# Two heads' scores in the two halves of the TensorE array, in an attention and mixture-of-experts kernel

**Profiler page.** How to read it: one execution, slowest core, us unless ns; L and a number is a source line. 1 busy time by engine, 2 the same in 40 slices (tenths; PEclk the granted TensorE clock), 3 DMA queues, 4 the chain that set the end, 5 groups by cost and what they waited for, 6 DMA issues and landing times.

```text
span 930.1 us, 18896 instructions
## 1 busy us (share of the span) xinstructions
PE 841.0 (90%) x5074; PEld 523.1 (56%) x5075; DVE 627.4 (67%) x1513; ACT 432.7 (47%) x865; POOL 253.5 (27%) x311
## 2 busy tenths in 40 slices
PE   4876766765999999988999999999999999999997
PEld 2653444433888888875445545555555455555553
DVE  5555555455677777766787777787877777778741
ACT  1222222220333333333466666566665666656664
POOL 3453443441000000000343026053080350620712
PEclk9977978885999999996699999999999999999999
DMA  6376776775433333358554547364655564556410
GB/s 211 114 224 184 216 218 200 221 199 155 111 105 103 102 102 102 102 142 178 105 102 112 97 97 153 69 118 109 137 123 105 99 129 95 116 108 113 92 47 24
DMA packets 88918, 119.45 MB, mean 128 GB/s; under 512 B 10795, under 2 KB 59981, under 8 KB 88781
## 3 DMA queue, kind: packets, MB, share of 16 engines
q1 hardware_dynamic: 82162, 101.71, 44.5%
q0 software_dynamic: 6144, 16.79, 7.4%
q10 hardware_dynamic: 576, 0.52, 0.2%
HBM read 71.75 MB, written 45.09 MB: 126 GB/s over the span
## 4 chain that ended last, share of the span: by engine, by line
PE 73%; DMA 16%; SPq 3%; DVE 3%; ACT 1%; issue 1%; ACTq 1%; POOL 0%; DVEq 0%; POOLq 0%
PE st_ps L720 19%; PE o_ps L732 16%; PE s_ps L677 16%; DMA qk_scr<-qk_lo 14%; PE s_ps L634 13%; PE misc L627 3%; PE st_ps L661 2%; PE misc L619 2%; SPq L354 1%; DVE qk_lo L924 1%; ACT qk_hi L807 1%; DMA stack<-stack 1%; PE o_ps L692 1%; PE misc L692 1%; PE st_ps L583 1%
## 5 line engine op out<-in xcount | busy, mean ns | idle before, releaser
L1096 DVE TENSOR_REDUCE nmax<-s_ps 128x1 f32<-128x512 f32 x512 | 337.3, 686 | 99.7 <-PE s_ps L634 97.5
L876 ACT ACTIVATE probs<-st_ps 128x512 f32<-128x512 f32 x512 | 289.9, 597 | 182.5 <-PE st_ps L720 181.2
L720 PE MATMUL st_ps<-stack 98*128 98x512 f32 x512 | 245.6, 483 | 2.6 <-DMA stack<-stack 2.0
L634 PE MATMUL s_ps<-stack 96*128 96x512 f32 x512 | 209.9, 421 | 10.5 <-DVE qk_lo L924 10.4
L720 PEld LDWEIGHTS st_ps<-stack 98*128 98x128 f32 x512 | 98.6, 193 | 123.9 <-ACT probs L876 96.5
L732 PE MATMUL o_ps<-probs,v_aug 128*32 128x256 f32 x2048 | 166.5, 398 | 0.3 <-ACT probs L876 0.2
L634 PEld LDWEIGHTS s_ps<-stack 96*128 96x128 f32 x512 | 103.4, 202 | 25.5 <-issue 12.0
L1195 POOL COPY v_aug<-v_st 128x256 f32<-128x256 f32 x32 | 12.6, 398 | 373.5 <-DMA v_st<-v_scr 207.4
L677 PE MATMUL s_ps<-wgu_hi,qk_hi 128*128 x288 | 104.0, 402 | 0.0
L732 PEld LDWEIGHTS o_ps<-probs,v_aug 128*32 128x32 f32 x2048 | 40.8, 108 | 94.1 <-issue 61.6
L835 ACT ACTIVATE work<-s_ps 128x256 f32<-128x256 f32 x72 | 27.6, 383 | 117.6 <-PE s_ps L677 117.6
(11 more groups left out here) (151 smaller groups left out, 1030.1 us busy)
## 6 DMA issues: line engine op xcount, KB each, us to landing
stack<-qk_scr SPq DMA_DIRECT2D x96, 256.0 KB, 4.6
work<-xg_scr SPq DMA_DIRECT2D x72, 128.0 KB, 2.0
yg_scr<-work SPq DMA_DIRECT2D x72, 128.0 KB, 1.7
work<-in_x SPq DMA_DIRECT2D x16, 512.0 KB, 6.8
qk_scr<-qk_hi SPq DMA_DIRECT2D x32, 256.0 KB
qk_scr<-qk_lo SPq DMA_DIRECT2D x32, 256.0 KB
stack<-qk_scr SPq DMA_DIRECT2D x64, 128.0 KB, 6.4
v_scr<-work SPq DMA_DIRECT2D x8, 512.0 KB
```

The costliest lines, as they stand in the source:

```text
L634: pe.matmul(s_ps[:, k % 4, :], stack[0:ZROW, g, 0, T * j + P * t:T * j + P * t + P], stack[0:ZROW, g, 1, T * j:T * j + T], start=True, sto ...
L720: pe.matmul(st_ps[:, n % 2, :], stack[0:KROWS, g, 1, T * j + P * t:T * j + P * t + P], stack[0:KROWS, g, 0, T * j:T * j + T], start=True, ...
L876: act.activation(probs[:, t % 2, T * j:T * j + T], st_ps[:, n % 2, :], ACT.Exp, scale=float(D) ** -0.5).then_inc(exp_done, 1)
L1096: dve.tensor_reduce(nmax[:, g % 2, k:k + 1], s_ps[:, k % 4, :], X, ALU.max, negate=True).then_inc(max_done, 1)
```

**Starting point.**

| | before |
|---|---|
| time, median of 3 | 930.83 us (928.47 to 935.85) |
| span of the profiled execution | 930.1 us |
| PE / PEld busy | 841.0 us (90%) / 523.1 us (56%) |
| DVE busy | 627.4 us (67%) |
| ACT busy | 432.7 us (47%) |
| POOL busy | 253.5 us (27%) |
| PE, share of the chain that ended last | 73% |

**Task.**

```
x = L0_attn_x                                   # (8, 512, 256) float32
xn = _layernorm(x, axis=-1)
x = x + attention(xn, ...) + experts(xn, ...)

# attention: 16 heads of 16, per batch of 512 tokens
q = _lora_linear(xn, Wq, bq, Aq, Bq); k = xn @ Wk.T + bk; v = _lora_linear(xn, Wv, bv, Av, Bv)
scores = jnp.einsum('bhqd,bhkd->bhqk', q, k) / np.sqrt(D)
weights = jax.nn.softmax(scores, axis=-1)
out = jnp.einsum('bhqk,bhkd->bhqd', weights, v)
attention = out.transpose(0, 2, 1, 3).reshape(B, T, C) @ Wo.T + bo

# experts: 4096 tokens, 8 experts, the best 2 of each token
router_logits = x_flat @ router_w + router_b
topk_weights = softmax(top_k(router_logits, k=2))
y = (_silu(x_e @ we_gate[e]) * (x_e @ we_up[e])) @ we_down[e]   # weighted, added per token
```

**Change tried.** The heads of a unit are split in two pairs of halves: even heads in rows 0 to 49 of the array, odd heads in rows 64 to 113. One score has 48 rows (the product of the two low parts is left out), the transposed one 50. `stack` holds two heads per row range, so it is half as wide, and `wgu_lo` gets a buffer of its own. The order of a step becomes: both transposed scores, both plain scores, the value products, then the small product. VectorE takes the maxima of two banks in one instruction. A stack is loaded by 8 DMAs in place of 5 and the maxima by 4 in place of 2; the constant rows are written once, for all slots, and the stacks of units 1 to 3 of the first batch are loaded together near the end of the expert stage.

```diff
@@ -25,8 +25,10 @@
 STEPS = 2 * TT
 EPS = 1e-5
 LORA_SCALE = 4.0
-ZROW = 96
-KROWS = 98
+HP = HG // 2
+NP = HP * TT
+SROWS = 48
+TROWS = 50
...
 
-        stack = sb("stack", [P, G, 2, HG * T], F32R)
+        stack = sb("stack", [P, G, 2, HP * T], F32R)
+        wgu_lo = sb("wgu_lo", [P, E, CC, 2 * C], F32R)
...
             pass
         probs = sb("probs", [P, 2, HG * T])
-        wgu_lo = stack[:, 2:4, :, :].rearrange("p g a n -> p (g a n)").rearrange("p (e k n) -> p e k n", e=E, k=CC)
...
-        nmax = sb("nmax", [P, 2, NS])
+        nmax = sb("nmax", [P, 2, 2, NP])
...
         N_W = 15
-        LO_SLOTS = (2, 3)
-        STACK_DMAS = 5
+        STACK_DMAS = 8
...
-        def tiles_ahead(kind, g, i, q):
-
-
-            n = 2 * i + q
+        def pairs_ahead(kind, g, i):
+
+
             if kind != "first" or g > 0:
-                return [(2, n)]
-            return [(1 + m // NS, m % NS) for m in (2 * n, 2 * n + 1)]
+                return [(2, i)]
+            return [(1 + m // NP, m % NP) for m in (2 * i, 2 * i + 1)]
...
             def load_stack(a, g):
 
 
-                cols, hs = bass.ds(a * T, T), slice(HG * g, HG * g + HG)
-                q_pair = qk_scr[0, hs, :, :, cols].rearrange("h l d n -> (l d) h n")
-                k_pair = qk_scr[1, hs, :, :, cols].rearrange("h l d n -> (l d) h n")
-                k_hi, k_lo = (qk_scr[1, hs, p, :, cols].rearrange("h d n -> d h n") for p in (0, 1))
-                for row, j, src in ((0, 0, q_pair), (32, 0, q_pair), (0, 1, k_pair), (32, 1, k_lo), (48, 1, k_hi)):
-                    dst = stack[row:row + src.shape[0], g, j, :].bitcast(F32).rearrange("p (h n) -> p h n", h=HG)
-                    sp.dma_start(dst, src).then_inc(stack_in[g], 16)
+                cols = bass.ds(a * T, T)
+                for r in range(2):
+                    hs = slice(HG * g + r, HG * g + HG, 2)
+                    q_pair = qk_scr[0, hs, :, :, cols].rearrange("h l d n -> (l d) h n")
+                    k_pair = qk_scr[1, hs, :, :, cols].rearrange("h l d n -> (l d) h n")
+                    q_hi, k_hi = (qk_scr[c, hs, 0, :, cols].rearrange("h d n -> d h n") for c in (0, 1))
+                    for row, j, src in ((0, 0, q_pair), (32, 0, q_hi), (16, 1, k_pair), (0, 1, k_hi)):
+                        row += 64 * r
+                        dst = stack[row:row + src.shape[0], g, j, :].bitcast(F32).rearrange("p (h n) -> p h n", h=HP)
+                        sp.dma_start(dst, src).then_inc(stack_in[g], 16)
 
             def load_max(b, g, freed):
 
                 sp.wait_ge(misc_free, freed)
-                for row, src in ((ZROW, nmax_hi), (ZROW + 1, nmax_lo)):
-                    sp.dma_start(stack[row:row + 1, g, 0, :].bitcast(F32).rearrange("p (r q) -> p r q", r=NS),
-                                 src[:, :].bitcast(F32)).then_inc(max_in[g], 16)
+                for r in range(2):
+                    for row, src in ((64 * r + SROWS, nmax_hi), (64 * r + SROWS + 1, nmax_lo)):
+                        sp.dma_start(stack[row:row + 1, g, 0, :].bitcast(F32).rearrange("p (k q) -> p k q", k=NP),
+                                     src[NP * r:NP * r + NP, :].bitcast(F32)).then_inc(max_in[g], 16)
...
-
-            def fixed_rows(g, signal):
-
-                for rows, j in ((slice(64, ZROW), slice(0, 2)), (slice(ZROW, KROWS), slice(1, 2))):
-                    sp.dma_start(stack[rows, g, j, :].bitcast(F32), stack[rows, 0, j, :].bitcast(F32)).then_inc(signal, 16)
...
-                if c == 1:
-                    fixed_rows(1, first_rows_in)
-                if c == SLOT_TILES - 1:
-                    sp.wait_ge(gu_full, SLOT_TILES)
-                    for g in LO_SLOTS:
-                        fixed_rows(g, rows_in)
-                        load_stack(0, g)
...
                 if c == SLOT_TILES - 5:
                     for q in range(2):
                         sp.wait_ge(qk_out[q], 64 * B)
-                    load_stack(0, 1)
+                    for g in range(1, G):
+                        load_stack(0, g)
...
-                    pe.wait_ge(max_done, NS * (u1 + 1))
-                    last = pe.transpose(bank[0:NS, 0:P], nmax[:, par, :], ident)
+                    pe.wait_ge(max_done, NP * (u1 + 1))
+                    last = pe.transpose(bank[0:NS, 0:P], nmax[:, par, :, :].rearrange("p r k -> p (r k)"), ident)
...
-            def score(v, g, k):
+            def score_pair(v, g, k):
 
                 j, t = k // TT, k % TT
-                wait_if(pe, max_done, NS * v + (k - 3))
-                pe.matmul(s_ps[:, k % 4, :], stack[0:ZROW, g, 0, T * j + P * t:T * j + P * t + P],
-                          stack[0:ZROW, g, 1, T * j:T * j + T], start=True, stop=True).then_inc(s_full, 1)
+                wait_if(pe, max_done, NP * v + (k - 1))
+                for r in range(2):
+                    rows = slice(64 * r, 64 * r + SROWS)
+                    last = pe.matmul(s_ps[:, 2 * (k % 2) + r, :], stack[rows, g, 0, T * j + P * t:T * j + P * t + P],
+                                     stack[rows, g, 1, T * j:T * j + T], start=True, stop=True)
+                last.then_inc(s_full, 1)
...
             def score_t(u, g, n):
 
-                t, j = n // HG, n % HG
+                t, j, r = n // HG, n % HG // 2, n % 2
+                rows = slice(64 * r, 64 * r + TROWS)
                 wait_if(pe, exp_done, NS * u + (n - 1))
-                pe.matmul(st_ps[:, n % 2, :], stack[0:KROWS, g, 1, T * j + P * t:T * j + P * t + P],
-                          stack[0:KROWS, g, 0, T * j:T * j + T], start=True, stop=True).then_inc(st_full, 1)
+                pe.matmul(st_ps[:, r, :], stack[rows, g, 1, T * j + P * t:T * j + P * t + P],
+                          stack[rows, g, 0, T * j:T * j + T], start=True, stop=True).then_inc(st_full, 1)
...
@@ -745,28 +742,23 @@
                     ahead = kind != "last" or g < 2
                     for i in range(STEPS):
                         if i == 0:
-                            pe.wait_ge(max_in[g], 32 * b + 32)
+                            pe.wait_ge(max_in[g], 64 * b + 64)
                             if kind == "first" and g == 0:
                                 pe.wait_ge(stack_in[1], 16 * STACK_DMAS)
-                                pe.wait_ge(first_rows_in, 16 * 2)
-                        if i == (STEPS // 2 if kind == "first" and g == 0 else 0):
-                            if kind == "first" and g == 0:
-                                pe.wait_ge(rows_in, 16 * 2 * len(LO_SLOTS))
-                            if ahead:
-                                a = b if g < 2 else b + 1
-                                pe.wait_ge(stack_in[(g + 2) % G], 16 * STACK_DMAS * a + 16 * STACK_DMAS)
-                        for q in range(2):
-                            score_t(u, g, 2 * i + q)
-                            if ahead:
-                                for n, k in tiles_ahead(kind, g, i, q):
-                                    score(u + n, (g + n) % G, k)
-                            if q == 0:
-                                for name in uses(kind, g, i):
-                                    use(b, kind, g, name)
-                            elif i >= 2:
-                                attend(u, g, i // 2 - 1, i % 2)
-                            elif kind != "first" or g > 0:
-                                attend(u - 1, (g - 1) % G, TT - 1, i)
+                        if i == (STEPS // 2 if kind == "first" and g == 0 else 0) and ahead:
+                            a = b if g < 2 else b + 1
+                            pe.wait_ge(stack_in[(g + 2) % G], 16 * STACK_DMAS * a + 16 * STACK_DMAS)
+                        score_t(u, g, 2 * i)
+                        score_t(u, g, 2 * i + 1)
+                        if ahead:
+                            for n, k in pairs_ahead(kind, g, i):
+                                score_pair(u + n, (g + n) % G, k)
+                        if i >= 2:
+                            attend(u, g, i // 2 - 1, i % 2)
+                        elif kind != "first" or g > 0:
+                            attend(u - 1, (g - 1) % G, TT - 1, i)
+                        for name in uses(kind, g, i):
+                            use(b, kind, g, name)
...
             def maxima(v, g, k):
-                dve.wait_ge(s_full, NS * v + (k + 1))
-                dve.tensor_reduce(nmax[:, g % 2, k:k + 1], s_ps[:, k % 4, :], X, ALU.max, negate=True).then_inc(max_done, 1)
-
-            for k in range(NS):
+                h = 2 * (k % 2)
+                dve.wait_ge(s_full, NP * v + (k + 1))
+                dve.tensor_reduce(nmax[:, g % 2, :, k], s_ps[:, h:h + 2, :], X, ALU.max, negate=True).then_inc(max_done, 1)
...
             def attention(b, kind):
                 for g in range(G):
                     for i in range(STEPS):
-                        for q in range(2):
-                            if kind != "last" or g < 2:
```

(24 more changed lines are left out.)

**Outcome.** New time over old: 0.950, so faster.

The changed kernel takes 885.25 us (median, 884.07 to 887.24) against 930.01 us of the kernel before timed beside it: ratio 0.950, 95% interval 0.946 to 0.955.

The account below looks back on a forecast made before the run. TensorE was taken as the limit, then a loop through ScalarE, giving steps of about 1.4 us. Savings 72 - 8 + 8 + 3 = 75 us took 930.8 to 856 us, range 838 to 888.

Parts of the forecast that it names:

- the border to attention: Between experts and attention: the 8.10 us constant-row copy disappears, but three stack loads delay result stores; net saving 3 us.
- the first unit: First attention unit, with two scores per transposed score: saves about 8 us.
- the small products: Small transposes and output projection between attention steps: stay as they are.
- two scores run side by side in the two halves of the array: Ordinary attention step: equal matmuls on different rows overlap, removing 2 x 0.23 us; TensorE alone would need about 1.25.
- a second loop, through the exponentials: Ordinary step: second transposed score waits for the previous step's second exponential; 1.7 and 1.12 us give about 1.4 per step.
- The 8 us set aside for ScalarE's copy and for more loads of the maxima: Per attention unit: ScalarE's once-hidden copy may give back 5 us, two more loads of the maxima some 3 more.
- the hold-up of result stores behind three stack loads: End of expert stage: stack loads issued ahead of result stores hold the expert tiles up, leaving net 3 us there.
- the case that the halves do not overlap: Attention steps: no overlap, 0.1 us per change on four matmuls, ScalarE loops stay; 955 us; slower by over 1% given 0.05.

**Why the prediction had the direction right and the gain too large.**

The prediction: 856 us, range 838 to 888, faster. Measured: 885.25 us, at the upper end of the range. The gain is 45 us where 75 were forecast. The terms that failed are the border to attention, the first unit and the small products.

**The main cause of the gain is that two scores run side by side in the two halves of the array; this step held.** A pair of scores passes in 0.33 to 0.34 us. With both heads of a pair put on the same rows (the even heads' scores taken twice, the odd heads' left out), all else unchanged, it takes 0.54 to 0.57 us, a step is back from a mean of 1.49 to 1.68 us, and a batch of attention from 54.9 to 62.4 us at the full clock; the kernel before had 61.3. That kernel as a whole took 1000 to 1056 us, because the granted clock stood at 0.50 until about 700 us; span times mean granted clock, an estimate of the time at the full clock, is 874 us for it, 825 for the changed kernel and 876 for the kernel before. With full-height scores and only the new order of a step, the mean ordinary step is 1.69 us against 1.71 and the kernel takes 922.7 us, so the order alone brings about 10 us, spread over all kinds of steps; what it is worth together with the two halves was not measured. Taking the maxima of the two banks with one instruction is worth nothing that shows: with two instructions 885.3 us. The Trainium skill, in "TensorE: Matmul & The Clock Gate", Part 3 on packing small matmuls, says that matmuls in different row groups run at the same time. The trace agrees, with 0.33 us for a pair on different rows and 0.57 on the same ones. The Trainium skill says in the same part that a weight load overlaps a matmul in flight only where the row group differs. Here the traces differ from it: in the kernel before, the weights of a full-height transposed score load at 600.65 while a full-height plain score, on the same rows, runs from 600.65 to 601.04.

```profile
600.65 0.19 PEld L720 LDWEIGHTS st_ps<-stack 98*128 98x128 f32 x1
```

**That a second loop, through the exponentials, sets the ordinary step held too, and was mis-sized by 0.1 us.** The prediction had two parts: 1.7 us from the start of a step to the second transposed score of the next one, through two exponentials, and 1.12 us from that score, through plain scores and value products, to the next start. Their mean gave 1.4 us. Measured are 1.75 (634.38 to 636.13) and 1.23 (636.13 to 637.36), mean 1.49. The second part grew because a late second transposed score no longer stands beside its partner: the first plain score runs beside it, and the second plain score is left alone, so 0.66 us pass from the second transposed score to the value products (636.13 to 636.79) in place of 0.55. The steps go by turns, 1.26 and 1.72 us; both together are 2.98, the sum of the two parts. Two runs confirm the loop: with the exponential of half of the columns left out no ordinary step is longer than 1.33 us, a batch takes 49.0 us and the kernel 845.8; with the plain scores crossed in ahead of the second transposed score, the second part is 1.00 us, the mean step 1.38 and the kernel 867.8 us. The Trainium skill, in "TensorEngine Tiling (Array Packing)", on the PSUM bottleneck, says that tiling speeds up TensorE but not what empties PSUM, which may then set the pace; the 5.9 us per batch that shorter exponentials give back agree.

**That the small products stay as they are was wrong.** Before, four transposes stretched a step by 0.44 us and an output projection by 0.87; now the next step begins 0.59 us after four transposes (633.79 to 634.38) and 1.06 us after an output projection (619.74 to 620.80). With the new order alone and full-height scores a step with four transposes was 0.43 us longer than an ordinary one and a step with a projection 0.85, nearly as before. A batch has 14 small products: 4 transposes of the maxima, 6 groups of four transposes and 4 output projections. They take 8.6 us (4 x 0.21, 6 x 0.59, 4 x 1.06) in place of 6.6 (4 x 0.11, 6 x 0.44, 4 x 0.87), 2.0 us more per batch. It makes up nearly all of the difference between the 54.9 us of a batch and the 52.8 that the prediction's terms give (61.3 less 32 x 0.3, plus 1.1 for copy and loads): behind a small product a step is short, which makes good most of what the ordinary steps lost; that these two nearly cancel was not foreseen, and is luck. Without the time of the small products a step averages 1.45 us (46.3 / 32), and the prediction's terms give 1.44 (46.2 / 32). The 8 us set aside for ScalarE's copy and for more loads of the maxima were not needed for the loads: TensorE waited for them once between 460 and 840 us, for 0.8 us. What the copy cost was not measured by itself. The 0.59 and 1.06 us stayed the same with both heads of a pair on the same 50 rows, so they do not come from the work side by side but go with 50 rows in place of 98; why was not isolated.

**The border and the first unit, forecast at 11 us, brought less than 2.** The 8.10 us of the copy of constant rows stood on the chain of waits, but TensorE waited for it only 2.04 us, as the first half of a unit ran meanwhile; the whole piece of a chain is not what its removal gives. And the hold-up of result stores behind three stack loads, for which the prediction took off 5 us, was larger: 24 loads took 12.06 us to issue, TensorE stood still for 10.39 us (2.39 before), and attention began at 425.24 us in place of 420.70. The first unit then took 21.4 us (to 446.64) in place of 27.6 (to 448.26). Of these 6.2 us, 2.0 are the wait for the copy, so 4.1 are left of the 8 that were forecast for the unit; between 420 and 440 us its granted clock was 0.50, where the kernel before had 0.67. With two of the three stacks loaded behind the last store attention begins at 417.98 and the kernel takes 877.3 us.

Sum of the gain by the markers that GpSimd sets once per batch: 0.8 us up to the first marker (some 4 us behind the end of the first unit), 7.5 to the second, 37.3 in the six batches to the last, 2.7 behind it; together 48 us between the two profiled executions, 45 between the medians. Against these 48 us, 27 of the 75 are missing: 10 up to the first marker and some 17 in the batches (the forecast held 64 for them, and they gave 47).

One sum of the prediction does not hold. It priced the case that the halves do not overlap, with 0.1 us for each change between them on four matmuls of a step, at 256 x 0.1 us and so at 955 us; four such changes are 0.4 us per step, 102 us in all, and give about 1033 us. The case did not come about, as the pairs do overlap.

**What to carry to other kernels.**

When two equal matmuls are put on two halves of the array, price the pair from the pair's start to what follows (here 0.33 us in place of 0.57 on the same rows), and then look for the loop that the faster engine now closes: the time from a step's start through the engine that empties the bank to the last matmul that needs it, and from there to the next step; their mean was the step here. Work that nobody waits for belongs ahead of the matmul that waits (here it gave 17 us more). Before counting a transfer on the chain as a gain, read how long the engine behind it really stood idle, and count how many issues a burst of loads puts ahead of the stores of a double buffer.

**What the runs showed of the hardware that was not expected.**

- With both heads on the same 50 rows of the array, the granted clock stayed at 0.50 from about 420 to 700 us although TensorE's records cover all of the time from 445 to 700 us; with the same work on two halves it rose at about 456 us. The two groups of times, 50 us apart, go with the clock: its mean was 0.874 to 0.877 in the three executions of 1000 to 1006 us, and 0.828 to 0.830 in the three of 1052 to 1056 us. What lets the clock rise was not settled.
- The next score begins 0.59 us after four 128-row transposes where it has 50 rows, and 0.41 us after them where it has 98 rows; behind an output projection it is 1.06 against 0.78 us. Part of the 0.78 comes back in the scores behind it, so a whole step with a projection is 0.85 us longer than an ordinary one there.
- One maximum over 2 x 512 elements takes 1.223 us, two over 512 take 1.37 us by the sum of their records and 1.29 us from the start of the first to the end of the second, and the kernel's time is the same.
